# Feed-forward weights dequantised beside the retention rows, by way of DRAM

### What does this kernel compute?

```python
x = layernorm(x + retention(x))     # 8 heads of 64, rotary q and k, decay, group norm per head, mish gate, wo
x = layernorm(x + memory(x, ctx))   # softmax(x ctx^T / sqrt(512)) ctx over 64 masked tokens of each row
x = layernorm(x + ffn(x))
# ffn: 4-bit weights in blocks of 64 with scales, and LoRA of rank 16
def dequant4bit(q, scale):
    return (q.astype(jnp.float32) - 7.5) * jnp.repeat(scale, 64, axis=1)
y1 = x1 @ dequant4bit(w_up_q, w_up_scale).T + b_up + x1 @ w_up_lora_a @ w_up_lora_b         # 512 -> 2048
y2 = relu(y1) @ dequant4bit(w_down_q, w_down_scale).T + b_down + relu(y1) @ w_down_lora_a @ w_down_lora_b
```

### Which lines change?

Each retention row but the last two takes five weight pieces, row 6 takes two. SyncE loads a piece's numbers, its scales and its LoRA factors (both in one block of 80x640). ScalarE and GpSimd split the factors, TensorE multiplies them (item `L` of the orders), ScalarE reads the product, VectorE scales, GpSimd adds, ScalarE takes the high part and GpSimd the low part, and SyncE stores both to DRAM (`wsc`). The up weights are loaded from there in the last retention row and the down weights at the start of the second block. In the memory readout the probabilities are written twice side by side before the transpose, so that the high parts fill partitions 0 to 63 and the low parts 64 to 127, and two matmuls over 128 partitions take the place of three over 64. `Prep` and its calls go.

```diff
 
 
 PASS_PROJ = [("G", p) for p in range(NP)] + [("V", c) for c in range(NC)]
-PASS_BOTH = [("ST", 0), ("ST", 1), ("ST", 2), ("G", 0), ("V", 0), ("ST", 3), ("G", 1), ("V", 1), ("G", 2), ("V", 2),
-             ("G", 3), ("V", 3)]
+PASS_BOTH = [("L", 0), ("L", 1), ("ST", 0), ("L", 2), ("ST", 1), ("L", 3), ("ST", 2), ("G", 0), ("V", 0), ("ST", 3),
+             ("G", 1), ("L", 4), ("V", 1), ("G", 2), ("V", 2), ("G", 3), ("V", 3)]
+PASS_LAST = [("L", 0), ("L", 1), ("ST", 0), ("ST", 1), ("ST", 2), ("G", 0), ("V", 0), ("ST", 3), ("G", 1), ("V", 1),
+             ("G", 2), ("V", 2), ("G", 3), ("V", 3)]
 PASS_RET = [("ST", p) for p in range(NP)]
 
-THEN_BOTH = [("G", 0), ("V", 0), ("ST", 3), ("T", 0), ("T", 1), ("G", 1), ("T", 2), ("V", 1), ("T", 3), ("G", 2),
+THEN_LAST = [("G", 0), ("V", 0), ("ST", 3), ("T", 0), ("T", 1), ("G", 1), ("T", 2), ("V", 1), ("T", 3), ("G", 2),
              ("T", 4), ("V", 2), ("T", 5), ("G", 3), ("T", 6), ("V", 3), ("T", 7)]
+THEN_BOTH = THEN_LAST[:7] + [("L", 4)] + THEN_LAST[7:]
 THEN_PROJ = [("G", 3), ("V", 0), ("T", 0), ("T", 1), ("V", 1), ("T", 2), ("T", 3), ("V", 2), ("T", 4), ("T", 5),
              ("V", 3), ("T", 6), ("T", 7)]
 THEN_RET = [("ST", 3)]
 
 
-def pass_order(ret, proj):
...
+class Stock:
+
+
+
+    def __init__(self, nc, sb, sem, qs, ss, ls, wsc):
+        self.nc, self.qs, self.ss, self.ls, self.wsc = nc, qs, ss, ls, wsc
+        self.q, self.w = sb("pc_q", [P, 2, 512], I32), sb("pc_w", [P, 2, 512])
+        self.l_raw, self.l_st = sb("pc_l_raw", [LK, P + 512]), sb("pc_l_st", [LK, P + 512], F32R)
+        self.l_sum = sb("pc_l_sum", [P, 512])
+        self.hl = sb("pc_hl", [P, 2, 512], F32R)
+        self.q_in, self.l_in = [sem(f"pc_q_in{i}") for i in range(2)], sem("pc_l_in")
+        (self.st_hi, self.st_lo, self.l_done, self.scaled, self.summed, self.hi_done, self.lo_done, self.stored) = (
+            sem(f"pc_{x}") for x in ("st_hi", "st_lo", "l_done", "scaled", "summed", "hi_done", "lo_done", "stored"))
+
+    def at(self, b, i):
+        return b * PIECES[True] + i
+
+    def all_stored(self, sp, b):
+
+        sp.wait_ge(self.stored, 16 * (1 + self.at(b, 0)))
+
+    def load_q(self, sp, b, i):
+        n, slot = self.at(b, i), i % 2
+        if i >= 2:
+            sp.wait_ge(self.lo_done, n - 1)
+        sp.dma_start(self.q[:, slot, :], self.qs[n]).then_inc(self.q_in[slot], 16)
+        for r in range(P // QB):
+            sp.dma_start(self.w[r * QB:(r + 1) * QB, slot, :],
+                         self.ss[n, r:r + 1, :].to_broadcast([QB, 512])).then_inc(self.q_in[slot], 16)
+
+    def load_lora(self, sp, b, i):
+        n = self.at(b, i)
+        if i:
+            sp.wait_ge(self.st_lo, 2 * n)
+        sp.dma_start(self.l_raw[:, :], self.ls[n]).then_inc(self.l_in, 16)
+
+    def store(self, sp, b, i):
+        n = self.at(b, i)
+        sp.wait_ge(self.lo_done, n + 1)
+        sp.dma_start(self.wsc[n].rearrange("a p c -> p a c"), self.hl[:, :, :].bitcast(F32)).then_inc(self.stored, 16)
+
+    def split_lora(self, act, b, i):
+        act.wait_ge(self.l_in, 16 * (self.at(b, i) + 1))
+        self.nc.scalar.activation(self.l_st[:, :], self.l_raw[:, :], ACT.Copy).then_inc(self.st_hi, 1)
+
+    def split_lora_lo(self, pool, b, i):
+        pool.wait_ge(self.st_hi, self.at(b, i) + 1)
+        for half, (at, cols) in enumerate(((L_AT[1], slice(0, P)), (L_AT[2], slice(P, P + 512)))):
+            part = (slice(at, at + R), cols)
+            self.nc.gpsimd.tensor_tensor(self.l_st[part], self.l_raw[part], self.l_st[part].bitcast(F32),
                                          ALU.subtract).then_inc(self.st_lo, 1)
+            pool.wait_ge(self.st_lo, 2 * self.at(b, i) + half + 1)
+
+    def product(self, pe, b, i, bank):
+        pe.wait_ge(self.st_lo, 2 * (self.at(b, i) + 1))
+        self.nc.tensor.matmul(bank[:, :], self.l_st[:, 0:P], self.l_st[:, P:P + 512],
+                              start=True, stop=True).then_inc(self.l_done, 1)
+
+    def read_product(self, act, b, i, bank, pas_read):
+        act.wait_ge(self.l_done, self.at(b, i) + 1)
+        self.nc.scalar.activation(self.l_sum[:, :], bank[:, :], ACT.Copy).then_inc(pas_read, 1)
+
+    def scale(self, dve, b, i):
+        slot = i % 2
+        dve.wait_ge(self.q_in[slot], 16 * 3 * (b * (3 - slot) + i // 2 + 1))
+        self.nc.vector.scalar_tensor_tensor(self.w[:, slot, :], self.q[:, slot, :], -7.5, self.w[:, slot, :],
+                                            ALU.add, ALU.mult).then_inc(self.scaled, 1)
+
+    def add(self, pool, b, i, pas_read, read):
+        pool.wait_ge(self.scaled, self.at(b, i) + 1)
+        pool.wait_ge(pas_read, read)
+        w = self.w[:, i % 2, :]
+        self.nc.gpsimd.tensor_tensor(w, w, self.l_sum[:, :], ALU.add).then_inc(self.summed, 1)
+
+    def hi(self, act, b, i):
+        n = self.at(b, i)
+        act.wait_ge(self.summed, n + 1)
+        act.wait_ge(self.stored, 16 * (1 + n))
+        self.nc.scalar.activation(self.hl[:, 0, :], self.w[:, i % 2, :], ACT.Copy).then_inc(self.hi_done, 1)
+
+    def lo(self, pool, b, i):
+        pool.wait_ge(self.hi_done, self.at(b, i) + 1)
+        self.nc.gpsimd.tensor_tensor(self.hl[:, 1, :], self.w[:, i % 2, :], self.hl[:, 0, :].bitcast(F32),
+                                     ALU.subtract).then_inc(self.lo_done, 1)
+
+
+
+def retention_phase(nc, w1_h, w1_l, x_tok, xT, x, wqkT, wvgT, woT, gnw, gnb, tab, consts, x1s, qs, ss, ls, wsc,
+                    up_in):
     with ExitStack() as stack:
...
             sp.dma_start(v_tok[:, :, :], wvg[:, :, 0:D]).then_inc(wv_in, 16)
 
             def part(b, ret, proj, more):
+                pieces = PIECES[more] if ret and proj else 0
+                if pieces:
+                    stock.all_stored(sp, b)
+                    stock.load_lora(sp, b, 0)
+                    stock.load_q(sp, b, 0)
+                    stock.load_q(sp, b, 1)
                 if more:
 
                     if ret:
...
                         sp.wait_ge(first_hi, NK)
                         sp.wait_ge(first_xlo, NK)
                     sp.dma_start(x_raw[:, :, :], xT[b + 2].rearrange("(k p) t -> p k t", p=P)).then_inc(x_in, 16)
-                if proj and not more:
-                    sp.wait_ge(xs_hi, NK * (B - 1))
-                    sp.wait_ge(xs_lo, NK * (B - 1))
-                    prep.load_small(sp)
-                    sp.wait_ge(prep.st_hi, 2)
-                    sp.wait_ge(prep.st_lo, 2)
-                    sp.wait_ge(t_done, 2 * NP * B)
-                    sp.wait_ge(s_done, (NC - 1) * B)
-                    prep.load(sp, len(prep.q))
-                if not proj:
-                    prep.load(sp, prep.pieces - len(prep.q))
+                for i in range(pieces):
+                    if i + 1 < pieces:
+                        stock.load_lora(sp, b, i + 1)
+                    stock.store(sp, b, i)
+                    if i + 2 < pieces:
+                        stock.load_q(sp, b, i + 2)
                 if ret and proj:
                     sp.wait_ge(x1_done, b + 1)
                     sp.dma_start(x1s[b].rearrange("(c p) n -> p c n", p=P), x_tok[:, :, :]).then_inc(x1_out, 16)
                     sp.wait_ge(x1_out, 16 * (b + 1))
                 if proj:
                     sp.dma_start(x_tok[:, :, :], x[b + 1].rearrange("(c p) n -> p c n", p=P)).then_inc(xtok_in, 16)
+                if not proj:
+                    sp.wait_ge(g_done, NP * B)
+                    sp.wait_ge(v_done, NC * B)
+                    sp.wait_ge(stock.stored, 16 * (1 + 2 * NF))
+                    for k in range(NK):
+                        for a, w in enumerate((w1_h, w1_l)):
+                            sp.dma_start(w[:, k, :].rearrange("p (f c) -> p f c", f=4).bitcast(F32),
+                                         wsc[4 * k:4 * k + 4, a].rearrange("f p c -> p f c")).then_inc(up_in, 16)
             run(sp, part)
 
         @block.tensor
 
             def pass_bank(b, ret, proj, item):
 
-                n = pass_order(ret, proj).index(item)
-                wait(pe, pas_read, pass_base(b) + n - 1)
+                n = pass_order(ret, proj, proj and not (isinstance(b, int) and b == B - 2)).index(item)
+                wait(pe, pas_read, pass_base(b) + n - (n > 0))
                 return pas[n % 2]
 
             def project_v(b, c, bank):
...
                     bank = pass_bank(b, ret, proj, (what, n))
                     if what == "ST":
                         head_stats(b, n, bank)
+                    elif what == "L":
+                        stock.product(pe, b, n, bank)
                     elif what == "V":
                         project_v(b + 1, n, bank)
                     else:
...
                         project_qk(b + 1, p)
                         if not ret and p:
                             stage("G", p - 1)
-                    if not proj:
-                        prep.products(pe, PIECES_BEFORE_PAIR[p])
+                    if ("L", p) in order:
```

(152 more changed lines are left out.)

93 lines of the change are left out of this document (24 added, 69 removed).

### What does the profiler show before the change?

One profiled execution on the slowest core, in us unless ns is written; L12 is line 12 of the kernel. 1 busy time (PEld: TensorE's weight loads), 2 busy tenths in 40 slices (PEclk: granted clock), 3 DMA queues, 4 the chain that ended last, 5 costly groups with the idle time before them and its releaser, 6 DMA issues.

```text
span 1510.2 us, 19736 instructions
## 1 busy us (share of the span) xinstructions
PE 1442.5 (96%) x7376; PEld 1168.2 (77%) x7376; DVE 819.0 (54%) x1510; ACT 392.2 (26%) x676; POOL 237.2 (16%) x196
## 2 busy tenths in 40 slices
PE   6999999999999998667999999999999999999997
PEld 5888888888888886445878878788788787887885
DVE  4778787887878787867224234242242342422412
ACT  4323222222323132213222222122221221222221
POOL 5130202020202123336001001001020010010200
PEclk9999999999999998666999999999999999999999
DMA  6000101011110103545002002001020020010000
GB/s 236 28 1 22 62 28 56 28 55 37 47 52 32 63 15 119 161 132 143 29 0 67 0 0 66 0 11 55 0 66 0 0 66 0 4 62 0 28 1 28
DMA packets 40637, 67.95 MB, mean 45 GB/s; under 512 B 9184, under 2 KB 9312, under 8 KB 40448
## 3 DMA queue, kind: packets, MB, share of 16 engines
q1 hardware_dynamic: 40608, 67.56, 14.0%
HBM read 51.82 MB, written 15.73 MB: 45 GB/s over the span
## 4 chain that ended last, share of the span: by engine, by line
issue 50%; POOL 3%; PE 2%; DVE 1%; DMA 0%; SPq 0%; ACT 0%; POOLq 0%; DVEq 0%; ACTq 0%
POOL x2b L1332 2%; POOL ln_rs L1318 0%; PE pxa L1023 0%; DMA mask_s<-in_mask 0%; DVE w_new L232 0%; PE pxa L1051 0%; DVE x_tok L1258 0%; PE pdn L219 0%; PE pxa L1002 0%; DVE bn6b L1248 0%; POOL wd_l L247 0%; PE pxa L1003 0%; PE pxa L1004 0%; DVE w_new L236 0%; DVE x_tok L1243 0%
## 5 line engine op out<-in xcount | busy, mean ns | idle before, releaser
L1173 DVE TENSOR_TENSOR hid_l<-hid,hid_h 128x512 fp32r<-128x512 f32 x128 | 94.9, 741 | 471.6 <-ACT hid_h L1134 471.3
L1133 ACT ACTIVATE hid<-pup,bup_s 128x512 f32<-128x512 f32 x128 | 88.2, 689 | 547.7 <-PE pup L1004 547.7
L1002 PE MATMUL pdn<-wd_h,hid_h 128*128 128x512 f32 x512 | 209.3, 409 | 0.0
L1002 PE MATMUL pup<-x_h,w_h 128*128 128x512 f32 x512 | 202.4, 395 | 0.0
L1003 PE MATMUL pdn<-wd_h,hid_l 128*128 128x512 f32 x512 | 202.3, 395 | 0.0
L1004 PE MATMUL pdn<-wd_l,hid_h 128*128 128x512 f32 x512 | 202.3, 395 | 0.0
L1003 PE MATMUL pup<-x_h,w_l 128*128 128x512 f32 x512 | 202.0, 394 | 0.0
L1004 PE MATMUL pup<-x_l,w_h 128*128 128x512 f32 x512 | 201.8, 394 | 0.0
L1002 PEld LDWEIGHTS pdn<-wd_h,hid_h 128*128 128x128 f32 x512 | 96.2, 188 | 30.1 <-issue 10.4
L387 PE MATMUL acc<-w_h,x_h 128*128 128x512 f32 x256 | 104.1, 407 | 13.9 <-POOL x_l L849 10.6
L740 DVE RECIPROCAL sc_T<-sc_T 128x512 f32<-128x512 f32 x32 | 107.1, 3347 | 16.1 <-ACT sc_T L627 16.1
(11 more groups left out here) (158 smaller groups left out, 2476.1 us busy)
## 6 DMA issues: line engine op xcount, KB each, us to landing
x_tok<-in_x SPq DMA_DIRECT2D x8, 1024.0 KB, 5.3
out<-z_out SPq DMA_DIRECT2D x30, 256.0 KB, 2.1
x_raw<-in_xT SPq DMA_DIRECT2D x7, 1024.0 KB, 7.1
x_scratch<-x_tok SPq DMA_DIRECT2D x7, 1024.0 KB, 4.4
x_tok<-x_scratch SPq DMA_DIRECT2D x7, 1024.0 KB, 5.5
x_raw<-in_qup SPq DMA_DIRECT2D x16, 256.0 KB, 4.4
qk_tok<-in_sup SPq DMA_DIRECT2D x32, 128.0 KB, 4.5
x2b<-in_qdn SPq DMA_DIRECT2D x16, 256.0 KB, 4.4
```

The source lines that it names most:

```text
L1002: nc.tensor.matmul(dst, lh, rh, start=first, stop=False)
L1133: nc.scalar.activation(hid[:, f % 2, :], pup[f % 2][:, :], ACT.Relu, bias=bup_s[:, f:f + 1])
L1173: return nc.vector.tensor_tensor(dst, a, hi.bitcast(F32), ALU.subtract)
```

### What were the times without the change?

| what | value |
|---|---|
| time, median of 3 runs | 1512.75 us (1511.8 to 1513.19) |
| the profiled execution's own time | 1512.0 us |
| its span | 1510.2 us |
| TensorE (PE) busy | 1442.5 us, 96% |
| VectorE (DVE) busy | 819.0 us, 54% |
| ScalarE (ACT) busy | 392.2 us, 26% |
| GpSimd (POOL) busy | 237.2 us, 16% |
| mean granted clock of TensorE | 0.967 |
| DMA | 67.95 MB, mean 45 GB/s |

### What happened to the run time?

New time over old: 1.0786, so slower.

The changed kernel takes 1631.46 us, median of 4 runs (1629.15 to 1633.81), against 1512.61 us before in the same comparison: a ratio of 1.0786, 95% interval 1.0768 to 1.0805. The prediction was 1625 us, slower.

What follows compares the result with a forecast made beforehand. TensorE, never idle in the retention rows, was taken to bound the kernel, so waits there are paid in full: 1513 + 84 + 31 + 7 + 24 - 25 - 6 = 1628 us; predicted 1625 us, range 1570 to 1685.

Steps and rivals of the forecast that it cites:

- Nothing stands idle on TensorE in the retention rows: Retention rows: pairs of heads follow every 8.72 us without a wait, so any TensorE wait is paid six or seven times.
- The wait at the first product: Rows 1 to 6: TensorE stalls some 14 us for the late-loaded LoRA block, 84 us in all.
- The loop from product to product: Later products of a row: the chain through rotation, add and split takes 11.5 us against 8.95, costing 31 us.
- The lower clock: After each long TensorE stall the granted clock is lower, adding 4 us each time, 24 us in all.
- The 32 products at 0.23 us: TensorE's added LoRA products themselves, 0.23 us each, add 7 us.
- The stretch between the blocks: From 590 to 700 us: dequantisation filling VectorE after the last projections leaves, saving about 25 us.
- Memory readout and what follows: Memory readout: one matmul in three goes but transposes are added, saving 6 us.
- The strongest way to the other side: LoRA block and splits arrive before TensorE needs them; only products are added, about 1489 us; chance of faster 0.07.

### Why was the prediction right?

The main cause, shown: in each row TensorE comes to a LoRA product whose factors SyncE has not yet loaded, because that load stands in SyncE's program behind the wait for the previous row's layer norm and the store of x1, and in the queue behind 1 MB of x_tok. TensorE was idle 13.72 us there in the row that was read, 83.6 us in six rows. With the row's first loads put ahead of that wait, and the second block ahead of x_tok and x_raw, and nothing else changed, the kernel took 1548.53 us instead of 1631.46. That is 82.9 us of the 175 that the rows lost; the whole kernel lost 119, since it won some 53 behind the rows.

Point by point:

- Nothing stands idle on TensorE in the retention rows, so a wait there is paid in full. Right: before, TensorE's list of waits from 150 to 450 us is empty, and rows 1 to 5 went from 74.2 to 102.7 us each.
- The wait at the first product, from the layer norm's end, 4.4 us of store, 5.3 us of queue and 3 us of splitting: forecast some 14 us, measured 13.72; forecast 84 us for six rows, measured 83.6. The three terms make only 12.7. The store took 4.4 us (265.56 to 269.99), the block 5.4 us from its issue, the split 2.6, and the 1.0 us between the issues of x_tok and of the block was in no term. What the forecast did not see is that the row's second block stands behind the same store, and behind x_raw too: with the first block and the first weight pieces alone put early, the kernel took 1591.45 us, and the second product waited 8.78 us in the row that was read.
- The loop from product to product, forecast 11.5 us against 8.95, so 2.6 us twice a row and 31 us in all: measured 12.2 us and waits of 2.81 us in the row that was read, 29.2 us in all. Taken out where the loads came early, it was worth 23.7 us (1548.53 to 1524.85, with the later products not waiting for their splits).
- The lower clock, forecast at 4 us behind each long wait, 24 us in all. Behind the wait that was read it cost about 2: from the product to the next projection TensorE took 5.35 us (279.06 to 284.41) at the lower level against 3.55 (289.99 to 293.54) at full clock. But the clock fell behind some of the shorter waits too, and over the retention rows it cost some 32 us. That is an estimate, from TensorE's busy time of 625.18 us at a mean clock of 0.92, and of 593.32 us for as many matmuls at 1.00 with early loads and one split a row.
- The 32 products at 0.23 us, forecast 7 us: the next matmul of TensorE begins 0.23 us behind a product that didn't wait (289.99, 290.22). No run took them out. With them and at full clock TensorE was busy 16.5 us longer in the rows than before (593.32 less 576.81). What the other 9 are was not tried; a matmul that starts behind a wait stands 0.34 us before the next and not 0.23 (302.08, 302.42).
- Not forecast at all: the added work fills VectorE and GpSimd, and from there TensorE waits. In the changed kernel this stands behind the stall: TensorE's idle time outside the waits for products was 29.7 us in the rows, 15.9 before. It shows once the stall is gone. With no later product waiting for its split, loading and splitting 25 blocks cost 18.2 us (1524.85 to 1506.63), and GpSimd's add and low part 18.6 us (1506.63 to 1488.00), by way of a VectorE subtraction that took 1411 ns beside them and 693 without.
- The savings were mis-sized as well, to the other side. The stretch between the blocks, forecast 25 us shorter for VectorE's dequantisation, was 38.0 shorter. TensorE was 13.6 us less idle there (28.0 for 41.6) and 24.4 us less busy (92.1 for 116.5): 30 LoRA products of 0.70 to 0.75 us, 20.4 us of records, had stood in it, which the forecast did not count. No run took the two apart. Memory readout and what follows, forecast 6 us, gave 15.4 us from the second softmax on, about 2 us a row (98.7 us from softmax to softmax, 100.7 before). Around each of a row's four readouts, from the matmul before to the second one behind, TensorE took 1.55 us before (759.95 to 761.50) and takes 0.94 (897.13 to 898.07). Of the 0.61 us, 0.23 is the matmul that went. The rest is that at the changes between 128 and 64 partitions the matmuls began 0.32 to 0.34 us apart and not 0.23, and there are no such changes now. Four times 0.61, less some 0.2 for two transposes more, makes 2.2 us for the 2.07 measured.

So the waits for products were forecast almost exactly (115 us, measured 112.8), and the total came out well because two errors met. The rows lost 174.9 us where the terms made 146: the clock took 8 more than forecast, the matmuls at full clock 9.5, the waits elsewhere 14, and the products' waits 2 less. And 22 us too little was saved behind them. That these 29 and 22 us nearly cancel is luck. The strongest way to the other side, in which the factors arrive in time and the kernel takes 1489 us, did not happen; with early loads and one split a row it still took 1506.63 us, because VectorE then set the pace.

What stays open: a row with early loads, one split, and thin GpSimd passes takes 78.7 us against 74.2. VectorE's pair of heads takes 9.25 us there (250.53 to 259.78 in its timeline) with no gap in it. Before, it took 8.71 us (239.48 to 248.19), 0.67 of them a gap. By the timelines the scaling pass adds 0.60 us and the three small passes over 128x1 add 0.72 (2.31 for 1.59). That this and the products are the whole of the rest was not tried by a run of its own.

### What carries over to other kernels?

When small work is put beside rows in which one engine never idles, look first at where its loads stand in the program of the engine that issues them: behind a wait for the end of the previous row they arrive a store and a queue too late, as the blocks of 80x640 did here in six rows. Moving one load only moves the stall to the next one behind the same wait, so follow every load of the row's first pieces. And price added passes not by their own engine's spare share but by whom they block.

### What did the runs show of the hardware that was not expected?

A VectorE instruction over 128x1 took 1.25 us when it began during a GpSimd pass, and ended within 0.02 us of that pass's end; alone it took 0.15 us. The kernel before had one such pass in a pair of heads, 1.28 us for 0.16. The low part of y took 1.65 us for 0.69, and ended 0.55 us behind the pass that it began in. Other VectorE work that ran beside GpSimd passes, such as statistics from PSUM (0.69 us at 252.65, during the add that began at 252.67), kept its time.

TensorE waits of 2.8 us brought the granted clock down in some places and not in others. Nine products of the changed kernel waited 2.77 to 2.81 us. In the 3 us behind them the clock was 1.00 in three places (the products at 96.97, 302.08 and 404.25), 0.80 in one and 0.50 to 0.58 in five. The state matmuls behind the product at 314.28 took 1.63 us for six, where those behind the product at 302.08, after an equal wait, took 0.91. What decides it was not tried.

TensorE's matmuls of 512 columns began 0.23 us apart over 128 partitions, and 0.32 to 0.34 us apart where one over 64 partitions met one over 128 (759.95 and 760.27, 760.84 and 761.16 in the kernel before).
